# A two-way Mamba-2 layer: decay rows spread over the partitions by DRAM transfers instead of selector products

## The diff under test

The rows s go through a DRAM scratch. The float32 s is transposed (one transpose a unit instead of four in bf16), copied to `s_rows`, exponentiated there once for the decays between chunks, and both are stored to `rows_dram`. Transfers with a partition broadcast bring them back: 4 of two heads each into `bs` (all 128 partitions, all eight heads kept), and 8 of one head each into `es` (64 partitions each). ScalarE applies Relu to (s of the token in the partition, minus bs) in four pieces of 128x128 a head, in place, then one Exp of 128x512 with scale -1; VectorE multiplies by gm in place. The selectors, the split of s into three bf16 pieces on GpSimd, and the banks `sbk` go; the projection banks `pj` become three and `py` two of its own. The orders of work of all engines are laid out anew (START, LOOP, LAST and each `reversed_scan` and `forward_scan`); GpSimd, in the orders, now issues all four `decayed_c` of a unit next to each other or nearly so.

```diff
-        sel = sb("sel", [P, NH, P], BF16)
-        selp = sb("selp", [P, NH, HP], BF16)
-        lx = sb("lx", [P, 2, T])
-        mx = sb("mx", [P, 4, T])
-        es = sb("es", [P, 2, T])
-        c2 = sb("c2", [P, 2, T])
+        s_rows = sb("s_rows", [NCH, 2, 2, Q])
+        bs = sb("bs", [P, NH, T])
+        es = sb("es", [P, KI, T])
...
-        pj, sbk, py, mi = banks("pj", 2), banks("sbk", 2), banks("py", 1), banks("mi", 2)
+        pj, py, mi = banks("pj", 3), banks("py", 2), banks("mi", 2)
...
+            def put_rows(phase, it, b, d):
+                bank, used = misc_use(phase, it, f"{d}ST")
+                sp.wait_ge(mi_free[bank], used + 2)
+                alone(sp)
+                for c in range(NC):
+                    sp.dma_start(rows_dram[d, 0, :, Q * c:Q * c + Q], s_rows[NH * c:NH * c + NH, d, 0, :]).then_inc(rows_stored, 16)
+
+            def put_decays(b, d):
+                sp.wait_ge(decays_ready, 2 * b + d + 1)
+                alone(sp)
+                for c in range(NC):
+                    sp.dma_start(rows_dram[d, 1, :, Q * c:Q * c + Q], s_rows[NH * c:NH * c + NH, d, 1, :]).then_inc(decays_stored, 16)
+
+            def pair_done(b, d, p):
+                if not (isinstance(b, int) and b == d == 0):
+                    bank, used = py_use(b - 1 + d, 1 - d, p)
+                    sp.wait_ge(py_full[bank], used + 1)
+                    alone(sp)
+
+            def repeat_heads(b, d, p):
+                if p == 0:
+                    sp.wait_ge(rows_stored, 16 * NC * (2 * b + d + 1))
+                    alone(sp)
+                pair_done(b, d, p)
+                sp.dma_start(bs[:, 2 * p:2 * p + 2, :], rows_dram[d, 0, 2 * p:2 * p + 2, :].partition_broadcast(P)).then_inc(bs_loaded[p], 16)
+
+            def repeat_decays(b, d, p):
+                if p == 0:
+                    sp.wait_ge(decays_stored, 16 * NC * (2 * b + d + 1))
+                    alone(sp)
+                pair_done(b, d, p)
+                for e2 in range(2):
+                    sp.dma_start(es[HP * e2:HP * e2 + HP, p, LATER[d]],
+                                 rows_dram[d, 1, 2 * p + e2, LATER[d]].partition_broadcast(HP)).then_inc(es_loaded[p], 16)
...
             def s_transposed(phase, it, b, d):
-                pe.wait_ge(piece_ready[PIECES - 1], 2 * b + d + 1)
+                released(phase, it, f"{d}S")
                 ps, full = misc(phase, it, f"{d}ST")
                 alone(pe)
-                pb = ps[:, 0:T // 2].bitcast(BF16)
-                for c in range(NC):
-                    mm = pe.transpose(pb[:, Q * c:Q * c + Q], spc[:, c, :], identb[:])
-                mm.then_inc(full, 1)
-
-            def spread(b, d, name):
...
-                if name[0] == "p":
-                    mm = pe.matmul(sbk[bank][:, LATER[d]], selp[:, 2 * n:2 * n + 2, :], st_bf[:, d, LATER[d]],
-                                   start=True, stop=True)
-                else:
-                    mm = pe.matmul(sbk[bank][:], sel[:, n, :], st_bf[:, d, :], start=True, stop=True)
-                mm.then_inc(sb_full[bank], 1)
+                pe.transpose(ps[0:NCH, 0:Q], s_all[:, d, 0].rearrange("p c h -> p (c h)"), ident).then_inc(full, 1)
...
-            def s_pieces(phase, it, d):
+            def row_copy(phase, it, d):
                 ps, free = misc(phase, it, f"{d}ST")
-                nc.scalar.activation(st_bf[0:SROWS, d, :], ps[0:SROWS, 0:T // 2].bitcast(BF16), ACT.Copy).then_inc(free, 1)
+                nc.scalar.activation(s_rows[:, d, 0, :], ps[0:NCH, 0:Q], ACT.Copy).then_inc(free, 1)
+
+            def row_decays(phase, it, d):
+                bank, used = misc_use(phase, it, f"{d}ST")
+                act.wait_ge(mi_free[bank], used + 2)
+                nc.scalar.activation(s_rows[:, d, 1, :], s_rows[:, d, 0, :], ACT.Exp).then_inc(decays_ready, 1)
...
-            def spread(b, d, name):
+            def bound(b, d, h):
                 u = 2 * b + d
...
-                        i = nc.scalar.activation(lx[:, n % 2, Q * c:Q * c + Q], sbk[bank][:, Q * c:Q * c + Q], ACT.Exp,
-                                                 bias=neg_s[:, d, o:o + 1])
-                    i.then_inc(sb_free[bank], 1)
-                else:
-                    act.wait_ge(c2_ready, KI * u + n + 1)
-                    nc.scalar.activation(es[:, n % 2, LATER[d]], sbk[bank][:, LATER[d]], ACT.Exp).then_inc(sb_free[bank], 1)
+                if h == 0:
+                    act.wait_ge(s_ready, u + 1)
+                act.wait_ge(bs_loaded[h // 2], 16 * (u + 1))
+                for c in range(NC):
+                    o = c * NH + h
+                    i = nc.scalar.activation(bs[:, h, Q * c:Q * c + Q], bs[:, h, Q * c:Q * c + Q], ACT.Relu,
+                                             bias=s_all[:, d, 0, c, h:h + 1], scale=-1.0)
+                i.then_inc(bounded, 1)
+
+            def decay(b, d, h):
+                act.wait_ge(bounded, NH * (2 * b + d) + h + 1)
+                nc.scalar.activation(bs[:, h, :], bs[:, h, :], ACT.Exp, scale=-1.0).then_inc(decayed, 1)
...
             def weights(phase, it, b, d, h):
...
-                bank, used = sb_use(b, d, f"h{h}")
-                dve.wait_ge(sb_free[bank], used + 2)
-                dve.tensor_tensor(mx[:, h % 4, :], lx[:, h % 2, :], gm[:], ALU.mult).then_inc(m_ready, 1)
+                dve.wait_ge(decayed, NH * u + h + 1)
+                dve.tensor_tensor(bs[:, h, :], bs[:, h, :], gm[:], ALU.mult).then_inc(m_ready, 1)
...
             def decayed_c(b, d, p):
...
-                pool.tensor_tensor(c2[:, p % 2, LATER[d]], cc[:, d, LATER[d]], es[:, p % 2, LATER[d]], ALU.mult).then_inc(c2_ready, 1)
+                pool.wait_ge(es_loaded[p], 32 * (2 * b + d + 1))
+                pool.tensor_tensor(es[:, p, LATER[d]], cc[:, d, LATER[d]], es[:, p, LATER[d]], ALU.mult).then_inc(c2_ready, 1)
```

More of the change, by code:

```diff
@@ L190, in banks, with ring @@
             return [ctx.enter_context(nc.psum_tensor(f"{name}{i}", [P, T], F32)) for i in range(n)]
-        pj, sbk, py, mi = banks("pj", 2), banks("sbk", 2), banks("py", 1), banks("mi", 2)
+        pj, py, mi = banks("pj", 3), banks("py", 2), banks("mi", 2)
         gm, = banks("gm", 1)
[L194 to L202, removed]
+        tail_t, tail_f = [pj[1], pj[2], py[1], gm], [py[0], pj[0], mi[0], mi[1]]
+        def ring(name, n=2):
+            return [sem(f"{name}_full{i}") for i in range(n)], [sem(f"{name}_free{i}") for i in range(n)]
+        pj_full, pj_free = ring("pj", 3)
         py_full, py_free = ring("py")
@@ L242, in pj_use @@
             n = NT * d + t
[L243 to L247, removed]
+            return n % 3, b * (2 * NT // 3) + n // 3
         def py_use(b, d, p):
[L250 to L252 removed]
+            n = KI * d + p
+            return n % 2, b * KI + n // 2
         def alone(eng):
@@ L324, in _ @@
             copy_c(0, 0)
+            put_rows("start", 0, 0, 0)
+            repeat_heads(0, 0, 0)
+            put_decays(0, 0)
+            repeat_decays(0, 0, 0)
+            repeat_heads(0, 0, 1)
+            repeat_decays(0, 0, 1)
+            repeat_heads(0, 0, 2)
+            repeat_decays(0, 0, 2)
+            repeat_heads(0, 0, 3)
+            repeat_decays(0, 0, 3)
             bank, used = misc_use("start", 0, f"w{2 * KI - 1}")
@@ L328, in _ @@
             copy_c(0, 1)
+            put_rows("start", 0, 0, 1)
+            repeat_heads(0, 1, 0)
+            put_decays(0, 1)
+            repeat_decays(0, 1, 0)
+            repeat_heads(0, 1, 1)
+            repeat_decays(0, 1, 1)
+            repeat_heads(0, 1, 2)
+            repeat_decays(0, 1, 2)
+            repeat_heads(0, 1, 3)
+            repeat_decays(0, 1, 3)
             def turn(it, more):
@@ L331, in turn @@
                     load_x("loop", it, it + 2)
+                put_rows("loop", it, it + 1, 0)
                 copy_c(it + 1, 0)
+                repeat_heads(it + 1, 0, 0)
+                put_decays(it + 1, 0)
+                repeat_heads(it + 1, 0, 1)
+                repeat_decays(it + 1, 0, 0)
+                repeat_heads(it + 1, 0, 2)
+                repeat_heads(it + 1, 0, 3)
+                repeat_decays(it + 1, 0, 1)
+                repeat_decays(it + 1, 0, 2)
+                repeat_decays(it + 1, 0, 3)
+                put_rows("loop", it, it + 1, 1)
                 store("loop", it, it, 0)
@@ L608, in reversed_scan @@
                 state(phase, it, b, 1, 0)
+                state(phase, it, b, 1, 1)
                 if more:
                     wait_xnt(phase, it)
-                state(phase, it, b, 1, 1)
-                if more:
[L613 to L632, removed]
-                    project(nxt, 0, 3)
[L634 to L639, removed]
+                    project(nxt, 0, 0)
+                    dt_project(phase, it)
+                    project(nxt, 0, 1)
+                    project(nxt, 0, 2)
+                    dt_transposed(phase, it)
+                squares(phase, it, b, 0)
```

(210 more changed lines are left out.)

396 lines of the change are left out of this document (127 added, 269 removed).

## The program it belongs to

```python
def _mamba2(x, Win, convw, convb, dtb, Alog, Dsk, normw, Wout):   # 8 heads of 64, state 64
    z, xBC, dt = split(x @ Win)
    xs, Bm, Cm = split(silu(causal_conv4(xBC) + convb))
    dt = softplus(dt + dtb)
    dA = exp(dt * -exp(Alog))
    def step(h, inp):                      # h: head x 64 x 64
        h = dA_t * h + dt_t * x_t (outer) B_t
        y = C_t . h
    y = (y + Dsk * xs) * silu(z)
    return (y * rsqrt(mean(y * y) + 1e-5) * normw) @ Wout
x = x + concat(_mamba2(ln(x), forward), flip(_mamba2(flip(ln(x)), reversed))) @ Wo + bo
x = x + ffn(ln(x))                         # W, plus V_r and C of rank 32
```

## The kernel as it stood

| | |
|---|---|
| device time, median of 3 | 683.64 us |
| profiled execution, its own time | 683.62 us |
| its span | 681.8 us |
| TensorE busy (PE) | 650.2 us, 95% |
| VectorE busy (DVE) | 517.7 us, 76% |
| ScalarE busy (ACT) | 480.1 us, 70% |
| GpSimd busy (POOL) | 388.0 us, 57% |
| DMA, data moved | 24.04 MB, mean 35 GB/s |
| granted TensorE clock, mean | 0.995 of full |

### Profiler output for the unedited kernel

One profiled execution on the slowest core, in us unless ns is written; L12 is line 12 of the kernel. 1 busy time (PEld: TensorE's weight loads), 2 busy tenths in 40 slices (PEclk: granted clock), 3 DMA queues, 4 the chain that ended last, 5 costly groups with the idle time before them and its releaser, 6 DMA issues.

```text
span 681.8 us, 13628 instructions
## 1 busy us (share of the span) xinstructions
PE 650.2 (95%) x4236; PEld 514.6 (75%) x4236; DVE 517.7 (76%) x1053; ACT 480.1 (70%) x1126; POOL 388.0 (57%) x467
## 2 busy tenths in 40 slices
PE   1699999999999999999999999999999999999996
PEld 1478778787788878887788877888687877888784
DVE  4769686986869779696769868697796968789453
ACT  4477867587875967769676787759677596766832
POOL 5035646577366754865465772757538664557833
PEclk9999999999999999999999999999999999999997
DMA  7310201012010211003010120101210020101100
GB/s 211 135 24 2 86 2 24 1 48 70 0 23 0 70 45 23 0 8 95 13 23 0 46 69 0 23 0 62 54 23 0 0 85 1 24 2 47 39 1 31
DMA packets 21561, 24.04 MB, mean 35 GB/s; under 512 B 3936, under 2 KB 17312, under 8 KB 21536
## 3 DMA queue, kind: packets, MB, share of 16 engines
q1 hardware_dynamic: 21536, 23.73, 12.1%
HBM read 13.24 MB, written 4.19 MB: 26 GB/s over the span
## 4 chain that ended last, share of the span: by engine, by line
PE 90%; DVE 5%; ACT 2%; issue 2%; POOL 1%; DVEq 0%; POOLq 0%
PE mi L536 16%; PE pj L393 10%; PE pj L395 10%; PE pj L394 9%; PE py L502 9%; PE py L514 7%; PE sbk L450 4%; PE mi L486 4%; PE mi L591 4%; PE mi L466 4%; PE sbk L447 2%; PE mi L522 2%; DVE xc L1255 1%; PE mi L457 1%; PE gm L473 1%
## 5 line engine op out<-in xcount | busy, mean ns | idle before, releaser
L1255 DVE SCALAR_TENSOR_TENSOR xc<-pj,cw,xc 128x511 f32<-128x511 f32 (+2 forms) x240 | 177.8, 741 | 33.9 <-ACT xc L847 31.0
L879 ACT ACTIVATE lx<-sbk,neg_s 128x128 f32<-128x128 f32 x512 | 141.6, 374 | 69.7 <-PE sbk L450 62.1
L393 PE MATMUL pj<-xnt_hi,w_hi 128*128 128x512 f32 x288 | 123.8, 430 | 9.1 <-DVE xc L1255 5.9
L1735 POOL TENSOR_TENSOR yg<-yg,sz 128x512 f32<-128x512 f32 x60 | 76.8, 1285 | 85.2 <-DVE yg L1305 85.2
L395 PE MATMUL pj<-xnt_hi,w_lo 128*128 128x512 f32 x288 | 114.3, 397 | 0.0
L394 PE MATMUL pj<-xnt_lo,w_hi 128*128 128x512 f32 x288 | 114.1, 396 | 0.0
L536 PE MATMUL mi<-wc,yg 128*128 128x256 f32 x480 | 113.9, 383 | 0.0
L536 PEld LDWEIGHTS mi<-wc,yg 128*128 128x128 f32 x480 | 88.1, 190 | 13.3 <-issue 2.3
L1267 DVE TENSOR_TENSOR xdt<-mi,dt 128x512 f32<-128x512 f32 x64 | 42.6, 686 | 61.1 <-PE mi L466 61.1
L1283 DVE TENSOR_TENSOR mx<-lx,gm 128x512 f32<-128x512 f32 x128 | 85.7, 681 | 2.3
L1743 POOL TENSOR_TENSOR sqsum<-sqsum,sq 128x512 f32<-128x512 f32 x45 | 57.6, 1281 | 48.9 <-ACT sq L898 48.2
(11 more groups left out here) (168 smaller groups left out, 1149.8 us busy)
## 6 DMA issues: line engine op xcount, KB each, us to landing
xin<-in_x SPq DMA_DIRECT2D x8, 512.0 KB, 3.6
cc<-bcm SPq DMA_DIRECT2D x32, 128.0 KB, 2.3
xres<-in_x SPq DMA_DIRECT2D x8, 512.0 KB, 3.5
out<-ot SPq DMA_DIRECT2D x32, 128.0 KB, 1.7
cz<-bcm SPq DMA_DIRECT2D x16, 128.0 KB, 2.4
yg<-in_fwin SPq DMA_DIRECT2D x2, 576.0 KB, 6.3
xs<-in_bwin SPq DMA_DIRECT2D x1, 576.0 KB, 4.6
sz<-in_bwin SPq DMA_DIRECT2D x1, 576.0 KB, 5.6
```

Of the source, the lines that this page charges most:

```text
L393: pe.matmul(ps[:], hi(k), xnt_hi[:, k, :], start=(k == 0), stop=False)
L879: i = nc.scalar.activation(lx[:, n % 2, Q * c:Q * c + Q], sbk[bank][:, Q * c:Q * c + Q], ACT.Exp, bias=neg_s[:, d, o:o + 1])
L1255: i = dve.scalar_tensor_tensor(xc[:, t, to], pj[bank][:, of], cw[:, d, t, KW - 1 - s:KW - s], xc[:, t, to], ALU.mult, ALU.add)
L1735: pool.tensor_tensor(yg[:, d, p, :], yg[:, d, p, :], sz[:, d, p, :], ALU.mult).then_inc(yg_ready, 1)
```

## Timing with the edit

Run time went down by 4.6%.

The kernel after takes 652.39 us (median of 4, 651.56 to 653.07) against 683.79 us before (683.4 to 685.52), a ratio of 0.9536 with a 95% interval of 0.9514 to 0.9557: 31.4 us less. Its profiled execution spans 649.7 us against 681.8.

The account below looks back on a forecast made before the run. The prediction took TensorE to bound the kernel in a steady row: 683.6 us, less 41 for the removed selector products, plus 12 given back by ScalarE and VectorE and the first unit's wait, about 655 us, range 641 to 690.

Parts of the forecast that it names:

- The 41 us of the chain: TensorE's removed products with `sel` and `selp`: 4% and 2% of the 681.8 us chain, some 27 and 14 us, together 41.
- the other engines keeping up: Condition on TensorE's saving: less work there shortens the steady row so long as the other engines keep up.
- The 12 us given back: All rows and the first unit: ScalarE and VectorE near 84% busy in fixed orders give back some 12 us in all.
- ScalarE and VectorE at 84% in fixed orders: Steady row of about 83 us: both engines near 84% busy, expected to give back part of the gain.
- the first unit's trip through DRAM: Start: only the first unit should wait for the DRAM round trip, a few microseconds, counted within the 12.
- ScalarE's 43 us: ScalarE's net added work: 75 us of 128x512 exponentials come, 31.9 us into `es` go; about 43 us, 5.4 a row.
- The row of 88 us: Steady row before the change: 88 us, of which TensorE works 87.37, VectorE 70.89 and ScalarE 63.34.
- The transfers: Loads into `bs`: four of 512 KB a unit, one landing after 3.6 us, against a unit of some 41 us; loaded ahead.
- The strongest way to the other side: ScalarE keeps its idle time, its added 43 us make TensorE wait: about 727 us; slower by over 0.3% had chance 0.20.

## Review

### Why the prediction was right, and which of its steps failed

The prediction said 655 us, as 683.6 less 41 for the products that TensorE no longer does, plus 12 given back; measured were 652.4. The first of the two terms was right in size and reason; that the second came near is luck, as will be seen. The main cause is the one it named: TensorE bounds the kernel, and the products with selectors were work on its path. With the products put back alone, on dummy operands, the new kernel took 689.5 us, so their removal is worth 37.1 us; and a steady row (one of the eight sequences, from a mark in the chain to the same mark), in which TensorE is busy 99% of the time before and after, fell from 79.82 to 74.54 us.

**The 41 us of the chain.** The prediction took the products' price from their share of the chain of work that ended last. Right in size: six steady rows fell by 5.28 us each, 42 for eight, of which the products measure 4.84 a row (38.7 for eight). The Trainium skill, in "TensorE: Matmul & The Clock Gate", section "Back-to-back issue gap", gives the isolated gap of a product as N/2.4 + 2.5 ns; an estimate by that page for 128 products of 512 columns and 64 of 384 is 38 us. The 38.7 us measured agree. The same section has 131 ns for a product of 512 columns in a sustained stream; the 38.7 us do not bear that out here, and the measurement decides. The view by lines of the kernel before had 63.5 us for the same products, because neighbours overlap there; taking the chain's shares was the right reading.

**A condition the prediction did not see.** It spoke of the other engines keeping up, and not of banks. With the products cut to 32 columns in the old kernel, in its old orders, the time fell only by 4 us, to 680.5: VectorE's part of the chain rose from 5% to 26%, and a row shortened by 0.6 us. With the new kernel held to two projection banks and one output bank, one projection moved so that it could run, it took 848.8 us, TensorE standing 16 us of a 99 us row, mostly for banks that VectorE still read. So the saving was collected with the two PSUM banks that the products also gave up, which became a third projection bank and a second output bank, and with orders laid out to use them. That these orders do not do it without those banks is shown; whether other orders would, or the banks with the old orders, was not tried.

**The 12 us given back.** The size was near, 10 us, by luck: the place and the reason were wrong in the main. The prediction put it on ScalarE and VectorE at 84% in fixed orders, so on every row, with a few microseconds for the first unit's trip through DRAM. ScalarE reached 88%, and the rows gave back nothing: without Relu and the second exponential, ScalarE 11.5 us lighter in 84, the kernel took 652.7 us and a row 74.5, the same. The loss is all outside the six steady rows, where two more rows' worth of products brought only 0.4 us instead of 10.6. The run with the products put back shows the same loss from the other side: outside the six rows it took 8.2 us more than the kernel before. The stretches up to the first mark and from the last, of the kernel before and then after (us, then busy time of PE, PEld, DVE, ACT, POOL, granted clock, DMA share, GB/s):

```profile
0.00:91.66 91.66, 70.71 (x412) 53.70 (x413) 64.47 (x125) 59.69 (x130) 41.57 (x67) 1.00 0.28 85
570.59:681.80 111.21, 104.28 (x681) 83.79 (x681) 74.10 (x155) 66.96 (x163) 57.88 (x64) 0.97 0.08 22
```

```profile
0.00:93.43 93.43, 69.35 (x377) 53.53 (x378) 62.47 (x121) 66.57 (x140) 27.82 (x33) 0.96 0.47 145
540.66:649.70 109.04, 99.74 (x657) 82.07 (x656) 75.72 (x157) 75.00 (x174) 58.43 (x58) 0.95 0.25 76
```

TensorE stands 27.9 us in the two stretches before and 33.4 after, 5.5 us more. It is busy 175.0 us before and 169.1 after, 5.9 less, where at the rows' price 10.6 us of work went; the rest, 4.7 us, is by estimate what the lower granted clock took (0.96 and 0.95 after, 1.00 and 0.97 before). The place at the start where both begin is seen in 10 us of the kernel before and then after, and in a row of TensorE's timeline after (start us, us, what, the idle time before it and what ended it):

```profile
40.00:50.00 10.00, 9.85 (x62) 7.61 (x60) 8.40 (x14) 7.87 (x19) 5.04 (x5) 1.00 0.01 2
```

```profile
40.00:50.00 10.00, 7.99 (x35) 6.67 (x36) 4.09 (x5) 7.68 (x14) 0.00 (x0) 0.66 0.41 119
```

```profile
41.89 0.80 PE L446 MATMUL pj<-xnt_hi,w_hi 128*128 128x512 f32 x1 [3.35 <-ACT sz L873]
```

TensorE stands 3.35 us for ScalarE, and its clock is then granted at 0.66 in the 10 us, part of them at the 1.2 GHz level: on the chain a projection product takes 0.43 us there, against 0.23 in a steady row. The end shows the same in the kernel after: from 600 to 610 us TensorE is busy 7.60 us, and from 610 to 620 us its granted clock is 0.83.

ScalarE's table loads just ahead of that wait looked like the culprit (start us, us, of ScalarE's timeline after):

```profile
35.74 1.28 ACT L850 ACT_TABLE_LOAD   x1
37.03 0.31 ACT L850 ACTIVATE s_rows<-s_rows 32x128 f32<-32x128 f32 x1
37.36 1.28 ACT L868 ACT_TABLE_LOAD   x1
```

but with that exponential moved to where its table is loaded anyway, the kernel took 653.8 us, no less. Only the first of the two loads was saved so, as the second is for the Silus behind it, and a load from DRAM of 5.10 us, held up by the later store, came onto the chain. So the 1.28 us are no price that can simply be taken back. Why TensorE stands longer at the end, and how much of the start's loss belongs to the order of the first unit, stays open.

**ScalarE's 43 us.** The prediction put ScalarE's net extra work at 43 us; it was 54.9. The Relu pieces take 158.8 us where the Exp pieces took 141.6, and the prediction had let them cost the same; the Exp of 128x512 took 77.2 us against 75 foreseen. With the 31.9 us of the exponentials into `es` gone, these make 62.5 us; ScalarE's other groups take 3.5 less, and some 4 us are overlaps of neighbouring records, which the engine's total counts once. Taking 11.5 us in 84 away from ScalarE changed nothing, so the miss cost nothing.

**The row of 88 us.** The prediction took a stretch of 88 us of the trace for a row. A row was 79.8 us and a unit 39.9. The sum did not use it, but the per-row shares did.

**The transfers.** A load of 512 KB was expected to land after 3.6 us and to hide behind a unit, but for a few microseconds that the first unit would wait. It lands after 4.8, and hides: with the transfers cut to one partition a row took 74.57 us. The wait in the first unit was not there in this form: ScalarE never stood for a load of decay rows in the trace after, and GpSimd 0.4 us for its own.

**The strongest way to the other side,** 727 us with ScalarE's added work on top of the time before, did not happen: it let ScalarE keep its idle time, and that fell from 202 to 115 us of the span.

### What to carry to other kernels

Where one engine is busy 99% of every steady row and holds 90% of the chain, the chain's share of a group of its work is what its removal is worth, but only if the next engine's order leaves room: try the cut alone, and look at which engine the chain moves to, as the busy share hardly tells (97% here, with the products cut and nearly nothing gained). Count what else the removed work held. Here two PSUM banks came with it, and the new kernel, in the orders made for them, is slower than the old one by a quarter without them. Measure a row by a mark that returns in the chain, and account for the start and the end apart from it.

### What the runs showed of the hardware

- A bf16 product of 32 columns in a run of others let the next group start after 0.04 us, one of 384 columns after 0.17 us, though the records give them 0.19 and 0.34 us.
- ScalarE's table load took 1.28 us in the trace, and the Exp behind it started 0.01 us after its end. The Trainium skill, in "ScalarE: Activation LUTs", section "What ACT_TABLE_LOAD costs", has about 1283 ns for the load, which agrees, and a total of about 2.66 us with a drain for each switch; here, between the end of the activation before (35.72) and the start of the one behind the load (37.03), lie 1.31 us, and the measurement decides.
- Relu of 128x128 from SBUF, in place, took 387 ns on average, Exp of the same shape from PSUM 374 ns: source and function together made a difference of 13 ns.
- Transfers of 46 MB more, up to 122 GB/s in a steady stretch, left VectorE's product of 128x512 with `gm` as it was: 677 ns against 681 ns.
